# Reading a skewed bias table back from device memory without waiting for the copies that fill its other columns

## The chip, the cores and the metric

One Trainium2 chip, one core. The time is device microseconds of one execution. The engines are called TensorE (PE in the profile; its weight loads PEld), VectorE (DVE), ScalarE (ACT), GpSimd (POOL) and SyncE (SP, which here only issues copies).

## What is computed

The reference runs a stack on x of 8 x 512 tokens with 128 channels, in float32:

```
x = x + 0.5 * ffn0(layernorm(x))        # silu(x Wg) * (x Wu), then Wd; hidden 384
x = x + attn0(layernorm(x))             # 16 heads of 64, causal
x = x + 0.5 * ffn0(layernorm(x))
x = x + 0.5 * moe(layernorm(x))         # 8 experts, top 2, capacity
x = x + attn1(layernorm(x))             # 16 heads of 8, causal
x = x + 0.5 * moe(layernorm(x))
```

The change concerns the bias of the first attention. It is added to the scores before the softmax:

```
rel  = pos[None, :] - pos[:, None]
idx  = clip(rel + 16, 0, 32)
bias = rel_table[idx]                   # (512, 512, 16 heads)
scores = q k^T / 8 + bias;  scores = -inf above the diagonal
```

For all keys that lie 16 or more positions before the query the bias is the head's first table entry. Only a band along the diagonal differs.

## The kernel before, in words

The stages run one after the other, each a block in which every engine has its own list of instructions in written order; waits on semaphores join them. A block ends with barriers over all five engines, and SyncE takes part with the end of its own list.

`first_ffn` (the first feed-forward) also prepares constants of the attention, through the functions that `wide_constants` returns. Tokens go in 8 groups of 512. On TensorE each group passes transposes (L245), up products (L364 to L366) and a down product (L376). Beside the last groups it takes the second layer norm, whose results the attention reads from `XTh` and `XTl`: statistics and variances on VectorE (L198, L205, L207), a reciprocal square root by power on GpSimd (L212), a Newton step on VectorE (L218 to L226), normalising on ScalarE (L235), transposes on TensorE (L245), a high part on ScalarE (L250) and the remainder on VectorE (L254). This layer norm has four pieces of 8 tiles; `after.power(pool, h)`, `after.newton(dve, h)` and `after.normalise(act, g)` are its steps (instruction names `f1m...`, `f1yn`).

The bias table `bias` (a0bias) is [128 queries, 16 heads, 512 columns]. Columns 0 to 255 hold the head's first entry everywhere. Columns 256 to 511 hold the band; it is the same for every block of 128 queries, and the score code reads it with an offset (L1020). How it is made:

- `band` (L711, L713), ScalarE, groups g = 0 to 3: `rows`, one identical row of 257 values per partition and head.
- `skew_rows` on SyncE: `rows` go to device memory (L699) and come back (L703) with a partition step of 256 instead of 257 elements, so that each partition sees its row moved on by one. It ends with waits for the copy back and for the projection weights.
- `left` (L726), ScalarE, groups g = 4 to 7: fills columns 0 to 255, four heads at a time. It signals `left_ok`.
- `mask` (L739), GpSimd: waits for `sk_in` (the copy back), and writes -1e30 above the diagonal in the last 128 columns.

SyncE's list is the input loads, the constants' loads (`prep.load`), `skew_rows`, a wait for `made` (set by GpSimd by 28 us), and then 18 copies of the zero tile `blank` to device memory: 16 into the slots of both expert stages (L302), two into the spare rows of the sums (L305). They are first needed in the expert stages.

GpSimd's list around the change, in written order (L333 is `added`, which adds a bias row to 4 tiles of x once their rows are normalised):

```
after.power(pool, 2)
prep.mask(pool)
added(4)
added(5)
after.power(pool, 3)
added(6)
added(7)
```

VectorE takes in the last group: gated(7, 0), gated(7, 1), after.low(3), gated(7, 2), after.newton(2), add(6), then after.low(4), add(7) with the last variances, after.low(5), after.newton(3), after.low(6), after.low(7). Here low(g) is L254, add is L459. TensorE takes after.turn(4), down(7), and then the turns 5, 6 and 7; turn 4 waits for ScalarE's rows of group 4, which wait for newton(2).

`wide_attention` then takes 64 steps of a head pair; TensorE starts it with L830. In each step GpSimd multiplies the probabilities by the reciprocal sum (L819), two heads in turn.

Of the kernel before, what the change touches and what calls it, by code (L numbers as in the profile page):

```python
# [55 lines left out]
def program(nc, x_in, wq, wk, wv, wp, bp, table, wg0, wu0, wd0,  # L56
# [3 lines left out]
    def sbuf(ctx, name, shape, dt=F):  # L60
        return ctx.enter_context(nc.sbuf_tensor(name, shape, dt))
# [4 lines left out]
    def sems(ctx, tag, *names):  # L66

        made = [nc.alloc_semaphore(name=f"{tag}_{n}") for n in names]

        def clear():  # L70
            nc.clear_and_free_semaphores(made)
            nc.all_engine_barrier()  # L72
        ctx.callback(clear)
        return made
# [5 lines left out]
    with top:  # L80
# [587 lines left out]
        def wide_constants(ctx, tag, d, scale, q_w, k_w, v_w, p_w, p_bias, relative):  # L668
# [8 lines left out]
            def prepare(pre):  # L677
                w_sb = sbuf(pre, f"{tag}w", [P, 3, H * d])
                row = sbuf(pre, f"{tag}row", [P, C])
                rel = sbuf(pre, f"{tag}rel", [P, 33 * H])  # L680
                rows = sbuf(pre, f"{tag}rows", [P, H, BAND])
                q_in, k_in, v_in, r_in, p_in, q_ok, hi_ok, lo_ok, rows_ok, left_ok, mask_ok, sk_out, sk_in = sems(
                    pre, f"{tag}p", "q_in", "k_in", "v_in", "r_in", "p_in", "q_ok", "hi_ok", "lo_ok", "rows_ok", "left_ok",
                    "mask_ok", "sk_out", "sk_in")
                tab = rel[:].rearrange("p (j h) -> p h j", h=H)
                prep = Parts()
                prep.row = row

                def load(sp):
                    sp.dma_start(rel[:], relative.broadcast_to([P, relative.shape[1]])).then_inc(r_in, 16)  # L690
                    sp.dma_start(row[:], p_bias.broadcast_to([P, C])).then_inc(r_in, 16)
                    for i, (src, arrived) in enumerate(((q_w, q_in), (k_w, k_in), (v_w, v_in))):
                        sp.dma_start(w_sb[:, i, :], src).then_inc(arrived, 16)
                    sp.dma_start(wp_sb[:], p_w).then_inc(p_in, 16)

                def skew_rows(sp):

                    sp.wait_ge(rows_ok, 8)
                    sp.dma_start(skew.ap().rearrange("h p c -> p h c"), rows[:]).then_inc(sk_out, 16)  # L699
                    sp.wait_ge(sk_out, 16)  # L700
                    shifted = bass.AP(skew, 0, [[BAND - 1, P], [P * BAND, H], [1, BAND - 1]])
                    sp.wait_ge(left_ok, 4)
                    sp.dma_start(bias[:, :, S - BAND + 1:S], shifted).then_inc(sk_in, 16)  # L703
                    sp.wait_ge(sk_in, 16)
                    sp.wait_ge(p_in, 16)

                def band(act, k):

                    hs = slice(4 * k, 4 * k + 4)
                    act.wait_ge(r_in, 32)  # L710
                    nc.scalar.activation(rows[:, hs, :], tab[:, hs, 0:1].broadcast_to([P, 4, BAND]), ACT.Copy).then_inc(rows_ok, 1)  # L711
                    act.wait_ge(rows_ok, 2 * k + 1)
                    nc.scalar.activation(rows[:, hs, P - 16 + 1:P + 1], tab[:, hs, 1:17], ACT.Copy).then_inc(rows_ok, 1)  # L713

                def wait_row(pool):
                    pool.wait_ge(r_in, 32)

                def scale_query(pool):
                    pool.wait_ge(q_in, 16)
                    nc.gpsimd.tensor_scalar(w_sb[:, 0, :], w_sb[:, 0, :], scale, None, ALU.mult).then_inc(q_ok, 1)  # L720

                def left(act, k):

                    hs = slice(4 * k, 4 * k + 4)
                    act.wait_ge(r_in, 32)
                    nc.scalar.activation(bias[:, hs, 0:S - BAND + 1], tab[:, hs, 0:1].broadcast_to([P, 4, S - BAND + 1]),  # L726
                                         ACT.Copy).then_inc(left_ok, 1)

                def high(act, i):
                    act.wait_ge((q_ok, k_in, v_in)[i], (1, 16, 16)[i])  # L730
                    nc.scalar.activation(Wh[:, i, :], w_sb[:, i, :], ACT.Copy).then_inc(hi_ok, 1)

                def low(pool, i):
                    pool.wait_ge(hi_ok, i + 1)
                    nc.gpsimd.tensor_tensor(Wl[:, i, :], w_sb[:, i, :], Wh[:, i, :].bitcast(F), ALU.subtract).then_inc(lo_ok, 1)

                def mask(pool):
                    pool.wait_ge(sk_in, 16)
                    nc.gpsimd.affine_select(out=bias[:, :, S - P:S], in_=bias[:, :, S - P:S], compare_op=ALU.is_ge,  # L739
                                            fill=NEG, base=0, pattern=[[0, H], [-1, P]], channel_multiplier=1).then_inc(mask_ok, 1)  # L740

                prep.load, prep.skew_rows, prep.band = load, skew_rows, band
                prep.wait_row, prep.scale_query, prep.left, prep.high = wait_row, scale_query, left, high
                prep.low, prep.mask = low, mask
                return prep
# [1352 lines left out]
```

## Time and profile before

| | us |
|---|---|
| median of 3 runs | 1888.25 |
| lowest and highest run | 1885.0, 1889.15 |
| the profiled execution's own time | 1888.55 |
| its span | 1886.8 |

Busy time over the span: TensorE 1496.2 us (79%), VectorE 1270.1 (67%), ScalarE 1057.2 (56%), GpSimd 666.8 (35%). In rows in order of time, the first number is the start from the begin of the span, the second the time taken, and in brackets stands the idle time of the engine before the instruction with what ended it; "x8" are eight instructions merged. A copy's row on SyncE's queue is the time of its issue, not of its transfer. The granted clock is a share of TensorE's 2.4 GHz.

### The profile page before, as it was taken

What the parts mean: (1) busy time and instruction counts of PE and PEld (TensorE: products, weight loads), DVE (VectorE), ACT (ScalarE), POOL (GpSimd) and SP (SyncE); (2) the same over time, 40 slices, a digit from 0 to 9 for tenths busy, and PEclk for the clock granted to TensorE, in tenths of its full rate; (3) what the DMA queues carried; (4) which work ended last, traced back from release to release, by engine and by line L of the source; (5) the groups of instructions that cost most, each with busy time, mean ns of one, the idle gap of its engine ahead of it and who ended that gap; (6) DMA issues with size and microseconds to landing.
All of it is one profiled execution on the core that took longest, in us unless ns stands there. A gap on an engine that the chain in (4) does not pass through costs nothing. (4 is left out here: it accounts for less than half of the span.)

```text
span 1886.8 us, 31711 instructions
## 1 busy us (share of the span) xinstructions
PE 1496.2 (79%) x10754; PEld 1115.1 (59%) x10754; DVE 1270.1 (67%) x4929; ACT 1057.2 (56%) x2527; POOL 666.8 (35%) x784
## 2 busy tenths in 40 slices
PE   6759999999999999876416951699999999541595
PEld 5636767676767667565316941466666666331595
DVE  7637777777777776574733538699989999574252
ACT  6547676767677676421102410599999999410241
POOL 3325555545454545310563651000000000056365
PEclk9969999999999999988657975599999999865798
DMA  3350000000000000001113531000000000101252
GB/s 110 105 114 1 1 1 1 1 1 2 1 1 2 1 1 1 1 13 45 34 52 73 118 46 33 1 2 1 2 1 1 2 1 1 46 31 54 66 121 30
DMA packets 75647, 52.86 MB, mean 28 GB/s; under 512 B 6424, under 2 KB 69658, under 8 KB 75488
## 3 DMA queue, kind: packets, MB, share of 16 engines
q1 hardware_dynamic: 59184, 40.03, 7.6%
q0 software_dynamic: 15616, 10.23, 3.9%
q8 instruction: 86, 1.41, 0.3%
q14 instruction: 73, 0.60, 0.1%
q10 hardware_dynamic: 688, 0.59, 0.1%
HBM read 28.25 MB, written 26.26 MB: 29 GB/s over the span
## 5 line engine op out<-in xcount | busy, mean ns | idle before, releaser
L819 POOL TENSOR_TENSOR a0prob<-a0prob,a0inv 128x512 f32<-128x512 f32 (+3 forms) x512 | 349.8, 720 | 331.1 <-DVE a0inv L1025 331.1
L969 ACT ACTIVATE a0prob<-a0prob,a0nm 128x512 f32<-128x512 f32 (+3 forms) x512 | 281.7, 553 | 35.2 <-DVE a0nm L1018 35.0
L1441 ACT ACTIVATE a1prob<-a1prob,a1nm 128x384 f32<-128x384 f32 (+3 forms) x512 | 251.4, 554 | 7.7 <-DVE a1nm L1529 6.1
L1529 DVE CUSTOM_DVE_ANT_0 a1prob<-a1ps,a1bias 128x256 f32<-128x256 f32 (+3 forms) x512 | 227.9, 485 | 31.7 <-issue 31.7
L1018 DVE CUSTOM_DVE_ANT_0 a0prob<-a0ps,a0bias 128x512 f32<-128x512 f32 (+3 forms) x512 | 231.2, 482 | 1.1 <-issue 1.0
L1295 PE MATMUL a1pt<-ident,a1prob 128*128 128x128 f32 x1280 | 190.2, 283 | 20.4 <-DVE a1PT L1538 19.2
L863 PE MATMUL a0pt<-ident,a0prob 128*128 128x128 f32 x1280 | 180.6, 280 | 5.2 <-POOL a0prob L819 4.4
L1295 PEld LDWEIGHTS a1pt<-ident,a1prob 128*128 128x128 f32 x1280 | 142.7, 142 | 59.4 <-DVE a1PT L1538 35.2
L863 PEld LDWEIGHTS a0pt<-ident,a0prob 128*128 128x128 f32 x1280 | 140.6, 141 | 48.9 <-POOL a0prob L819 18.1
L1665 POOL MEMSET m2wg<- 128x128 f32 x1 | 0.2, 204 | 461.3 <-POOLq L72 461.3
L871 PE MATMUL a0pm<-a0PT,a0V 128*64 128x512 f32 (+3 forms) x1024 | 158.0, 445 | 0.0
L1031 DVE COPY a0PT<-a0pt 128x256 f32<-128x256 f32 (+1 forms) x256 | 136.8, 554 | 16.1 <-PE a0pt L863 16.1
L1538 DVE COPY a1PT<-a1pt 128x512 f32<-128x512 f32 (+1 forms) x192 | 114.9, 599 | 15.3 <-PE a1pt L1295 14.8
L974 ACT ACTIVATE a0PT<-a0pt 128x512 f32<-128x512 f32 x128 | 75.0, 586 | 76.5 <-PE a0pt L863 76.5
L871 PEld LDWEIGHTS a0pm<-a0PT,a0V 128*64 128x64 f32 x1024 | 65.0, 137 | 87.1 <-issue 45.8
L1448 ACT ACTIVATE a1PT<-a1pt 128x512 f32<-128x512 f32 x192 | 94.6, 519 | 21.2 <-PE a1pt L1295 18.4
L841 PE MATMUL a0ps<-a0Kh,a0Qh 64*128 64x512 f32 (+3 forms) x512 | 97.0, 375 | 0.7 <-DVE a0nm L1018 0.7
L969 ACT ACTIVATION_READ_ACCUMULATOR a0prob<-a0prob,a0nm 128x1 f32 x512 | 97.4, 190 | 0.0
L959 ACT ACTIVATE a0Qh<-a0pm 128x512 fp32r<-128x512 f32 x64 | 38.3, 599 | 93.0 <-PE a0pm L832 92.9
L1008 DVE TENSOR_TENSOR a0Ql<-a0pm,a0Qh 128x512 fp32r<-128x512 f32 x64 | 44.2, 691 | 59.7 <-ACT a0Qh L959 59.7
L1302 PE MATMUL a1pm<-a1PT,a1Vp 128*32 128x512 f32 (+3 forms) x1024 | 81.8, 438 | 3.3 <-DVE a1PT L1538 3.3
L841 PE MATMUL a0ps<-a0Kh,a0Ql 64*128 64x512 f32 (+3 forms) x512 | 83.3, 322 | 0.0
(391 smaller groups left out, 3471.8 us busy)
## 6 DMA issues: line engine op xcount, KB each, us to landing
m1w<-in_W SPq DMA_DIRECT2D x24, 256.0 KB, 3.6
m2w<-in_W SPq DMA_DIRECT2D x24, 256.0 KB, 3.7
slots<-blank SPq DMA_DIRECT2D x16, 330.0 KB, 7.1
m1in<-slots SPq DMA_DIRECT2D x8, 330.0 KB, 3.3
m2in<-slots SPq DMA_DIRECT2D x8, 330.0 KB, 3.3
skew<-a0rows SPq DMA_DIRECT2D x1, 2056.0 KB, 8.7
a0bias<-skew SPq DMA_DIRECT2D x1, 2048.0 KB, 8.5
summed<-x SPq DMA_DIRECT2D x1, 2048.0 KB, 8.9
```

What stands on the lines that cost most here:

```text
L819: c = nc.gpsimd.tensor_tensor(s, s, inv[n % 2][a][:, i:i + 1].broadcast_to([P, (i + 1) * P]), ALU.mult)
L841: s = nc.tensor.matmul(bank[:, at:at + w], x_[p][r, q], y_[p][r, 0:w], start=(j == 0), stop=(j == 2))
L863: t = nc.tensor.transpose(pt[bank][:, o:o + P], prob[n % 2][a][:, at:at + P], ident[:])
L871: m = nc.tensor.matmul(po[a * d:(a + 1) * d, j * P:S], V[:, j, (h + a) * d:(h + a + 1) * d], PT[a][:, KEYS[j]:KEYS[j] + S - j * P], start= ...
L969: nc.scalar.activation(s, s, ACT.Exp, bias=negmax[n % 2][a][:, i:i + 1], scale=-1.0, accum_out=total[n % 2][a][:, i:i + 1]).then_inc(exp_o ...
L1018: nc.vector.tensor_tensor_reduce(out=prob[n % 2][a][:, START[i]:START[i] + w], in0=bank[:, at:at + w], in1=bias[:, n % PAIRS * 2 + a, S - ...
L1031: nc.vector.tensor_copy(PT[a][:, KEYS[j]:KEYS[j] + w], pt[k % 2][:, 0:w]).then_inc(td_ok, 1)
L1295: t = nc.tensor.transpose(bank[:, o:o + P], prob[n % 2][a][:, at:at + P], ident[:])
L1441: nc.scalar.activation(s, s, ACT.Exp, bias=negmax[n % 2][a][:, i:i + 1], scale=-1.0).then_inc(exp_ok, 1)
L1448: nc.scalar.activation(PT[a][:, KEYS[j]:KEYS[j] + w], pt[k % 2][:, 0:w], ACT.Copy).then_inc(ta_ok, 1)
L1529: nc.vector.tensor_tensor_reduce(out=prob[n % 2][a][:, START[i]:START[i] + w], in0=bank[:, at:at + w], in1=bias[:, n % G4 * G4 + a, S - w: ...
L1538: nc.vector.tensor_copy(PT[a][:, KEYS[j]:KEYS[j] + w], pt[k % 2][:, 0:w]).then_inc(td_ok, 1)
```

## The change

The read back of the table no longer waits for `left_ok`. The semaphore is still signalled, and nobody else waits for it. The copy writes columns 256 to 511, `left` columns 0 to 255.

```diff
@@ -699,7 +699,6 @@
                     sp.dma_start(skew.ap().rearrange("h p c -> p h c"), rows[:]).then_inc(sk_out, 16)
                     sp.wait_ge(sk_out, 16)
                     shifted = bass.AP(skew, 0, [[BAND - 1, P], [P * BAND, H], [1, BAND - 1]])
-                    sp.wait_ge(left_ok, 4)
                     sp.dma_start(bias[:, :, S - BAND + 1:S], shifted).then_inc(sk_in, 16)
                     sp.wait_ge(sk_in, 16)
                     sp.wait_ge(p_in, 16)
```

## Rows read from the trace of the kernel before

**Rows 1.** Busy time by stretch; columns: stretch, length, busy us (instructions), granted clock, DMA share, GB/s.

```profile
core 0: us, PE busy (x) PEld busy (x) DVE busy (x) ACT busy (x) POOL busy (x), PEclk, DMA share, GB/s
...
84.00:100.00 16.00, 1.39 (x13) 1.15 (x12) 3.81 (x20) 2.61 (x6) 6.20 (x5) 0.61 0.96 263
```

**Rows 2.** SyncE's queue in order of time: start, us, line, copy.

```profile
46.15 0.38 SPq L699 DMA_DIRECT2D skew<-a0rows  x1
82.44 0.38 SPq L703 DMA_DIRECT2D a0bias<-skew  x1
90.91 17.53 SPq L302 DMA_DIRECT2D slots<-blank  x16
...
110.03 1.43 SPq L305 DMA_DIRECT2D out_y<-blank  x1
```

**Rows 3.** GpSimd in order of time, with the idle time before an instruction.

```profile
42.70 2.37 POOL L735 TENSOR_TENSOR a0Wl<-a0w,a0Wh 128x1024 fp32r<-128x1024 f32 x1
...
75.77 1.66 POOL L212 TENSOR_TENSOR f1mrs<-f1mve,half 128x8 f32<-128x8 f32 x1 [2.45 <-DVE f1mve L207]
91.04 2.01 POOL L739 TENSOR_SCALAR_AFFINE_SELECT a0bias<-a0bias 128x2048 f32<-128x2048 f32 x1 [13.61 <-DMA a0bias<-skew]
...
95.46 1.64 POOL L212 TENSOR_TENSOR f1mrs<-f1mve,half 128x8 f32<-128x8 f32 x1
```

**Rows 4.** VectorE in order of time, at and around the Newton steps.

```profile
44.08 1.01 DVE L218 TENSOR_TENSOR f1mt<-f1mrs 128x8 f32<-128x8 f32 x1
...
78.75 0.16 DVE L218 TENSOR_TENSOR f1mt<-f1mrs 128x8 f32<-128x8 f32 x1
...
87.14 0.17 DVE L207 TENSOR_SCALAR f1mve<-f1mmv 128x8 f32<-128x8 f32 x1
...
97.13 0.17 DVE L218 TENSOR_TENSOR f1mt<-f1mrs 128x8 f32<-128x8 f32 x1 [9.23 <-POOL f1mrs L212]
...
104.96 0.69 DVE L254 TENSOR_TENSOR XTl<-f1tp,XTh 128x512 fp32r<-128x512 f32 x1 [2.64 <-ACT XTh L250]
```

**Rows 5.** ScalarE in order of time, the end of the feed-forward.

```profile
79.76 1.65 ACT L235 ACTIVATE f1yn<-x,f1mshift,f1mrstd 128x128 f32<-128x128 f32 x4 [1.77 <-DVE f1mshift L226]
81.31 1.04 ACT L726 ACTIVATE a0bias<-a0rel 128x1024 f32<-128x1024 f32 x1
...
82.73 1.64 ACT L235 ACTIVATE f1yn<-x,f1mshift,f1mrstd 128x128 f32<-128x128 f32 x4
```

**Rows 6.** TensorE in order of time, the attention's first matmul.

```profile
114.28 0.76 PE L830 MATMUL a0pm<-XTh,a0Wh 128*128 128x512 f32 x1 [9.98 <-PEq L72]
```

**Rows 7.** SyncE's barrier instructions between 111 and 112.1 us: duration in ns, first and last start.

```profile
L72 SPq DRAIN  x1: 7/7/7, 111.9 to 111.9; - x1
```

**Rows 8.** Copies of the page: line or tensors, queue, count, KB each, us from issue to landing.

```profile
slots<-blank SPq DMA_DIRECT2D x16, 330.0 KB, 7.1
...
skew<-a0rows SPq DMA_DIRECT2D x1, 2056.0 KB, 8.7
a0bias<-skew SPq DMA_DIRECT2D x1, 2048.0 KB, 8.5
```

**Rows 9.** Busy time while the rows go out; columns as in rows 1.

```profile
47.00:53.00 6.00, 5.82 (x37) 4.88 (x36) 4.42 (x14) 4.61 (x12) 1.29 (x1) 1.00 1.03 326
```

**Rows 10.** Busy time and granted clock early in the attention; columns as in rows 1.

```profile
116.00:120.00 4.00, 4.00 (x14) 3.16 (x14) 1.38 (x2) 2.53 (x5) 0.00 (x0) 0.73 0.01 3
...
126.00:136.00 10.00, 7.96 (x39) 5.79 (x40) 4.49 (x21) 6.48 (x20) 5.46 (x8) 0.66 0.01 2
...
136.00:146.00 10.00, 10.00 (x75) 6.81 (x74) 7.95 (x33) 7.59 (x24) 5.47 (x8) 1.00 0.00 0
```

**Rows 11.** GpSimd in order of time, the first three head pairs of the attention.

```profile
127.84 5.46 POOL L819 TENSOR_TENSOR a0prob<-a0prob,a0inv 128x512 f32<-128x512 f32 x8 [23.37 <-DVE a0inv L1025]
139.14 5.47 POOL L819 TENSOR_TENSOR a0prob<-a0prob,a0inv 128x512 f32<-128x512 f32 x8 [5.83 <-DVE a0inv L1025]
148.67 5.47 POOL L819 TENSOR_TENSOR a0prob<-a0prob,a0inv 128x512 f32<-128x512 f32 x8 [4.06 <-DVE a0inv L1025]
```

**Rows 12.** Queue of instructions, from the page: packets, MB, share of 16 engines.

```profile
q8 instruction: 86, 1.41, 0.3%
```

## The prediction

> **What bounds the kernel now.** I asked first for busy time and granted clock by stretch. From 84 to 100 us TensorE works 1.39 of 16 us, its granted clock sinks to a mean of 0.61 of full speed, and the DMA engines are 96% busy [rows 1]: a hole between the first feed-forward and the first attention. Then SyncE's queue in order of time [rows 2]. It sends the sheared rows out at 46.15, but issues the read back only at 82.44, and after that no copy until 90.91: in the program's order the read back waits for `left_ok`, and everything behind it for `sk_in`. Sixteen copies of `blank` (17.53 us of queue, 1.10 each where the lone issue at 82.44 took 0.38) and two more end at 110.03 + 1.43 = 111.46 us.
>
> Next GpSimd in order of time [rows 3]. The mask at 91.04 sat idle for 13.61 us until the copy back landed. Behind it on the same engine, in written order, stand two row additions and the reciprocal square root of the last piece, at 95.46. VectorE shows who waits for that [rows 4]: the variances were ready at 87.14 + 0.17 = 87.31, the Newton step began at 97.13. From there the tail runs as a chain, ScalarE's normalising, TensorE's transposes, ScalarE's high part, to VectorE's last remainder, 104.96 + 0.69 = 105.65 [rows 4]. The attention's first matmul starts at 114.28 [rows 6].
>
> So two waits lie on top of each other. The arithmetic of the stage ends at 105.65, 5.81 us before SyncE's queue does. The first DRAIN of the barrier comes at 111.9, 0.4 us after SyncE's last issue and 6.2 after the last arithmetic [rows 7]. So it was SyncE that held the barrier at 111.9, and the 2.4 us from there to 114.28 are the barriers themselves.
>
> **The change, part by part.** It removes one wait. No instruction and no byte is added.
>
> *The read back.* Issued at 46.15, the rows need 8.7 us to land, so `sk_out` passes at 54.85; the read back needs 8.5 us [rows 8]. It can be issued at about 54.9 and lands at 63.5, not at 91. Both terms are hidden: GpSimd reaches the mask only at 77.43.
>
> *SyncE's queue.* `p_in` and `made` are long fulfilled. The eighteen `blank` copies take 111.46 - 90.91 = 20.6 us of queue; started at 63.5 they end at 84.1. SyncE then no longer ends the stage, with some 14 us in hand. They move under busy engines. The cost I take for that is zero: while the rows went out (47 to 53) the DMA engines were 103% busy and TensorE still worked 5.82 of 6 us [rows 9].
>
> *GpSimd's queue.* After the square root at 75.77, ending 77.43, the mask runs at once, 2.01 us, to 79.44 [rows 3]. The two additions behind it wait for ScalarE's rows: group 4 ends at 79.76 + 1.65 = 81.41, group 5 at 82.73 + 1.64 = 84.37 [rows 5]; the two took from 93.05 to 95.46 before, 1.2 each, so the second ends near 85.6, before the variances at 87.31. The last square root then starts at 87.39, not 95.46: 8.07 us earlier. That is what the compute chain gains, if nothing else moves.
>
> *What the mask now runs beside.* It meets VectorE's Newton step of the third piece, whose first instruction starts at 78.75 [rows 4], inside 77.43 to 79.44. The nearest row: the same two-input instruction at 44.08 took 1.01 us in place of about 0.16, ending at 45.09, just as GpSimd's 2.37 us operation from 42.70 did (45.07) [rows 3, 4]. Copied here it ends at 79.44, not 78.91: 0.53 us later. Lower bound: zero, if a one-input mask doesn't block it. Upper bound: the whole 2.01 us, if the mask began just before it. I take 0.53, since the positions are known. It is on the path: ScalarE's normalise had waited 1.77 us for this step [rows 5], TensorE turns the result ahead of the last down product, and that product feeds the variances at 87.14. The Trainium skill, "SBUF — State Buffer", section "Who interferes with whom", says that a VectorE instruction with two SBUF inputs and a GpSimd one that reads SBUF exclude each other for the whole instruction. The row at 44.08 agrees. It speaks against this change; without it the sum would be 0.5 us better.
>
> *The sum.* The last remainder ends at 105.65 - 8.07 + 0.53 = 98.1. The DRAIN, taken 0.4 later as behind SyncE, is at 98.5, not 111.9: 13.4 us. The first matmul comes at 114.28 - 13.4 = 100.9. The stage ends 13.4 us sooner although the compute chain moved by 7.5 only, since both waits had the same source. After that the attention stage runs 10.00 us of 10 on TensorE [rows 10], and nothing of the later work depends on when it started, so all of it moves by 13.4. What is late next is the compute chain itself, by 14 us over SyncE.
>
> The profiled execution took 1888.55 us (span 1886.8), 0.3 above the median 1888.25. The sum gives 1888.55 - 13.4 = 1875.15 on it; against the median, 1888.25 - 13.4 = 1874.85, given as 1874.9.
>
> *The clock.* The mean of 0.61 over 84 to 100 is 12.5 of 16 us at half speed (0.61 = 1 - 0.5 x 0.78): TensorE's clock fell to 1.2 GHz near 87.5, once it had run out of work, and 0.73 over 116 to 120 [rows 10] puts its return to 2.4 GHz near 118.2, some 4 us into the attention. Both ends move with the work, so I take zero. A second fall comes early in the attention: the mean over 126 to 136 is 0.66 of full speed, then 1.00 [rows 10]. I can't say from the rows whether it repeats when the stage starts elsewhere. Its price: GpSimd's starts are 127.84, 139.14, 148.67, so the step with the fall is 11.30 against 9.53, 1.8 us [rows 11]. If TensorE was the bound throughout, about 6.8 of those 10 us were at half speed (0.66 = 1 - 0.5 x 0.68), worth at most 3.4. So from -3.4 (no fall) to +3.4 (one more, or one twice as long).
>
> **Rivals.**
> (a) *Only the compute term comes.* If SyncE's queue drained so slowly beside busy engines that it again ended the stage, the gain would shrink. It decides from 34.6 us of queue in place of 20.6. Doubled, to 41.2, it ends at 104.7: gain 6.8, 1881.5 us. Against it: copies beside busy engines moved 326 GB/s, and those beside idle ones in the gap 263 [rows 1, 9]. 2%.
> (b) *The clock moves.* No second fall in the attention: 1871.5 to 1873.1. A longer one: 1876.7 to 1878.3. For it: the fall in [rows 10] comes while TensorE works 7.96 of 10 us. 20%, both sides together.
> (c) *Slower: code loading behind the blank copies.* Queue 8 moved 86 packets, 1.41 MB, so 16 KB each [rows 12], all of it instructions. In 64 to 84 us four engines work and need code while a `blank` copy lands 7.1 us after its issue [rows 8]. If a fetch waits as long, a stall of up to 7.1 us a time falls on TensorE or VectorE, and both chains behind it. It decides from 13.4 us, so from two such stalls; with three, 21.3 - 13.4 = 7.9 slower: 1896.2. Against it: 47 to 53 us had the same load and TensorE lost 0.18 us. One partial stall of 3 us gives 1877.9. Over 13.4: 2%; a few us: 6%. The Trainium skill, "Runtime: NRT & Kernel Launch", section "Instruction fetch mechanics", has the sequencer fetch 16 KiB blocks by its own queue ahead of need; the packets' size agrees, and by it this rival fails, as by the row at 47 to 53.
> (d) *The wait isn't what holds the read back.* Then nothing moves: 1888.3. The ends fit too well: `left`'s last copy, ScalarE at 81.31 + 1.04 = 82.35, and the issue at 82.44 [rows 2, 5]. 1%.
>
> **How the numbers follow.** Forecast 1874.9, with 69% for it as it stands. The range takes the clock's -3.4 and 0.5 for a median of few runs below; above, the clock's +3.4 and 1.2 of a small stall: 1871.0 to 1879.5. Its sum on the path could miss by the mask's bounds, from +0.53 to -1.48, which lies within. It leaves out (a), the large stalls, (d), and something for what I haven't seen. A measurement of this kernel can tell about 0.2%, 3.8 us, from no change; every case but (c) at its worst and (d) is past it. Faster 0.96, same 0.02, slower 0.02.
>
> **What would show it.** Right: the read back issued near 55, `blank` from about 63.5 to 84.1; the mask at 77.4 with no idle time ahead; the Newton step's first instruction at 78.75 taking 0.7 us, not 0.16; the last square root near 87.9; first DRAIN near 98.5 by VectorE; first attention matmul near 100.9. Wrong: a SyncE queue that ends after 98, "issue" idle time on TensorE or VectorE between 64 and 88, or a different number of slow-clock stretches in the attention.

## The result and the profile after

The changed kernel takes 1876.34 us (median of 4 runs, 1874.59 to 1877.1), the kernel before 1888.45 (4 runs, 1885.0 to 1889.15): a ratio of 0.9938, 95% interval 0.9921 to 0.9955. That is 12.1 us less by the medians; 13.4 were forecast. Two later comparisons of the same pair gave 0.9931 (0.9915 to 0.9948) and 0.9924 (0.9910 to 0.9938). By the ratios the three give 11.7, 13.0 and 14.4 us, so these times don't tell 12.1 from 13.4; what fell short of 13.4 is read from the profiles below. The profiled execution took 1875.81 us, span 1874.1.

SyncE's queue after the change, in order of time, answers to [rows 2]:

```profile
46.20 0.38 SPq L699 DMA_DIRECT2D skew<-a0rows  x1
55.08 0.38 SPq L702 DMA_DIRECT2D a0bias<-skew  x1
63.44 18.58 SPq L302 DMA_DIRECT2D slots<-blank  x16
...
83.44 1.68 SPq L305 DMA_DIRECT2D out_y<-blank  x1
```

The read back is issued at 55.08, once the rows have landed (54.9 forecast), and not at 82.44. The zero copies follow at 63.44, and the queue ends at 83.44 + 1.68 = 85.12 (84.1 forecast), no longer at 111.46.

GpSimd in order of time, to be read beside [rows 3], where the mask had 13.61 us of idle time ahead of it:

```profile
75.83 1.66 POOL L212 TENSOR_TENSOR f1mrs<-f1mve,half 128x8 f32<-128x8 f32 x1 [2.45 <-DVE f1mve L207]
77.44 2.02 POOL L738 TENSOR_SCALAR_AFFINE_SELECT a0bias<-a0bias 128x2048 f32<-128x2048 f32 x1
...
85.01 1.27 POOL L333 TENSOR_TENSOR x<-x,a0row 128x512 f32<-128x512 f32 x1 [1.69 <-ACT f1yn L235]
87.95 1.65 POOL L212 TENSOR_TENSOR f1mrs<-f1mve,half 128x8 f32<-128x8 f32 x1 [1.68 <-DVE f1mve L207]
```

The mask follows the square root at once, and the last square root starts at 87.95, not at 95.46. VectorE in order of time, beside [rows 4]:

```profile
78.80 0.68 DVE L218 TENSOR_TENSOR f1mt<-f1mrs 128x8 f32<-128x8 f32 x1
...
87.70 0.17 DVE L207 TENSOR_SCALAR f1mve<-f1mmv 128x8 f32<-128x8 f32 x1
...
89.64 0.17 DVE L218 TENSOR_TENSOR f1mt<-f1mrs 128x8 f32<-128x8 f32 x1 [1.17 <-POOL f1mrs L212]
...
97.46 0.69 DVE L254 TENSOR_TENSOR XTl<-f1tp,XTh 128x512 fp32r<-128x512 f32 x1 [2.64 <-ACT XTh L250]
```

The first instruction of the Newton step takes 0.68 us in place of 0.16, as it sits beside the mask: it ends at 79.48, the mask at 79.46. The variances come at 87.70, 0.56 later than before. The last remainder ends at 98.15 in place of 105.65. Then TensorE, beside [rows 6]:

```profile
100.84 0.77 PE L829 MATMUL a0pm<-XTh,a0Wh 128*128 128x512 f32 x1 [4.05 <-PEq L72]
```

The attention starts at 100.84 in place of 114.28: 13.44 us sooner, 13.4 forecast. The first DRAIN, the instruction with which each engine enters the barrier, is on SyncE at 98.4, 0.3 after VectorE's last remainder, beside [rows 7]:

```profile
L72 SPq DRAIN  x1: 7/7/7, 98.4 to 98.4; - x1
```

Busy time by stretch (length, busy us of TensorE, weight loads, VectorE, ScalarE, GpSimd, then granted clock, DMA share, GB/s), the second line beside [rows 1], the others beside [rows 10]:

```profile
64.00:84.00 20.00, 16.95 (x111) 14.46 (x110) 13.94 (x43) 13.68 (x27) 7.82 (x6) 1.00 1.16 242
84.00:100.00 16.00, 4.03 (x25) 2.98 (x23) 5.31 (x23) 5.90 (x14) 5.44 (x4) 0.66 0.33 77
106.00:107.00 1.00, 1.00 (x5) 0.77 (x5) 0.00 (x0) 0.60 (x1) 0.00 (x0) 0.94 0.00 0
116.00:118.00 2.00, 0.69 (x7) 0.23 (x4) 0.74 (x2) 1.41 (x6) 2.00 (x5) 0.59 0.04 8
122.00:124.00 2.00, 2.00 (x19) 1.78 (x18) 1.07 (x9) 0.79 (x4) 0.00 (x0) 0.71 0.00 0
126.00:136.00 10.00, 10.00 (x73) 6.33 (x69) 7.98 (x32) 7.66 (x22) 5.47 (x8) 1.00 0.00 0
```

From 64 to 84 us the DMA engines are now busy where they had been idle. The granted clock comes back to full in the 107th microsecond (0.94 from 106 to 107 means near 106.1): 5.3 us into the attention. Before it took 3.9. The second fall is at 116.4 to 123.2 (0.59 and 0.71). In the kernel before the same stretches by single microseconds put the return at 118.1 (0.93 from 118 to 119) and the second fall at 128.4 to 135.2 (0.69 from 128 to 129, 0.90 from 135 to 136), 6.8 us long as well. Those three moments moved by 12.0 us each, while the work under them moved by 13.4. GpSimd's starts, beside [rows 11], show how much of the gain was lost again:

```profile
115.04 5.47 POOL L818 TENSOR_TENSOR a0prob<-a0prob,a0inv 128x512 f32<-128x512 f32 x8 [18.07 <-DVE a0inv L1024]
126.65 5.47 POOL L818 TENSOR_TENSOR a0prob<-a0prob,a0inv 128x512 f32<-128x512 f32 x8 [6.14 <-DVE a0inv L1024]
136.18 5.47 POOL L818 TENSOR_TENSOR a0prob<-a0prob,a0inv 128x512 f32<-128x512 f32 x8 [4.06 <-DVE a0inv L1024]
```

The first is 12.80 us sooner than before, the second and third 12.49. So 0.64 us went in the first head pair and 0.31 in the second. From there to the last head pair nothing more is lost: GpSimd's last start of the attention, before and after, is still 12.52 apart.

```profile
779.87 5.46 POOL L819 TENSOR_TENSOR a0prob<-a0prob,a0inv 128x512 f32<-128x512 f32 x8 [3.35 <-DVE a0inv L1025]
```

```profile
767.35 5.47 POOL L818 TENSOR_TENSOR a0prob<-a0prob,a0inv 128x512 f32<-128x512 f32 x8 [3.35 <-DVE a0inv L1024]
```

The start of the second feed-forward's first VectorE instruction tells the rest; before, after, and in a second profile of the changed kernel (e4 below), which had a span of 1869.4:

```profile
802.86 1.64 DVE L117 BATCH_NORM_STATS2 f2nst<-x 128x6 f32<-128x128 f32 x8 [0.84 <-PEq L72]
```

```profile
790.99 1.64 DVE L117 BATCH_NORM_STATS2 f2nst<-x 128x6 f32<-128x128 f32 x8 [0.84 <-PEq L72]
```

```profile
787.35 1.64 DVE L117 BATCH_NORM_STATS2 f2nst<-x 128x6 f32<-128x128 f32 x8 [0.84 <-PEq L72]
```

The attention, from its first matmul to there, lasted 688.6 us before, 690.2 after and 686.6 in the second profile (100.73 to 787.35). The instructions are the same in all three. Between the two profiles of one and the same kernel its length differs by 3.5 us.

The granted clock from the last head pair to the end of the attention, before, after and in e4:

```profile
779.00:803.00 24.00, 17.45 (x116) 12.01 (x116) 6.42 (x20) 3.24 (x10) 5.46 (x8) 0.93 0.00 1
```

```profile
766.00:791.00 25.00, 18.66 (x120) 13.24 (x118) 6.76 (x20) 3.72 (x12) 5.47 (x8) 0.86 0.00 1
```

```profile
766.00:788.00 22.00, 14.95 (x114) 11.22 (x112) 5.97 (x20) 2.39 (x8) 5.46 (x8) 1.00 0.00 1
```

So there is a third fall: 3.4 us at half speed before, 6.8 after, none in e4. GpSimd's last start lies 22.99 us ahead of the second feed-forward before, 23.64 after and 21.33 in e4, so this end accounts for the other 0.65 us of the 1.57. Between 140 and 760 us the granted clock is 1.00 in all three. In all, the attention spent some 14.1 us at half speed before, 18.9 after and 10.6 in e4, in the same order as its lengths.

### The profile page after: what moved, and what is told of

The parts are those of the page before. It is cut to its first block and busy times, and to the rows that moved or that the text cites. A ratio compares the mean times of both kernels' runs of the same rounds, so it can differ in the third digit from the quotient of the medians.

```text
span 1874.1 us, 31710 instructions
## 1 busy us (share of the span) xinstructions
PE 1495.9 (80%) x10754; PEld 1114.8 (59%) x10754; DVE 1270.9 (68%) x4929; ACT 1057.8 (56%) x2527; POOL 668.2 (36%) x784
## 5 line engine op out<-in xcount | busy, mean ns | idle before, releaser
L1874 POOL DMA_INDIRECT summed<-m1res,m1token x40 | 61.8, 1544 | 58.7 <-DVE m1res L2027 44.9
```

## The experiments

**Which wait was worth what.** Theory: two followers of the removed wait were late, SyncE's queue, which held the barrier, and GpSimd's list, which held the arithmetic. The queue's end lay over the other's. Rival A: only GpSimd's wait counts. Rival B: only the queue counts. Three versions keep the wait for `left_ok` and move one follower, or both, out from behind it. The changed kernel ran beside them.

e1, the zero copies moved ahead of the wait, in `skew_rows` (`zeros` is the wait for `made` and the loops of L299 to L306, which are gone from behind it):

```diff
                     shifted = bass.AP(skew, 0, [[BAND - 1, P], [P * BAND, H], [1, BAND - 1]])
+                    zeros()
                     sp.wait_ge(left_ok, 4)
```

> Kernel before, its wait for left_ok kept; only the 18 blank copies move ahead of that wait, so SyncE's queue ends at about 82.8 (the read back's issue) plus its landing, 90.9. The mask still waits until 91.0. My theory (SyncE's queue held the barrier over the compute chain): the arithmetic still ends at 105.7, first DRAIN at 106.0 in place of 111.9, so 5.9 us faster, about 1882.5. Rival A (GpSimd's wait is all that counts, the queue's end is hidden): 1888.4. Rival B (the wait's whole worth lies in the queue): 13 us faster, 1875.

Measured 1882.06 us (6 runs) against 1889.11, ratio 0.9967 (0.9954 to 0.9979): 6.2 us faster by the ratio. SyncE's last two issues, in order of time:

```profile
78.82 1.71 SPq L305 DMA_DIRECT2D out_y<-blank  x1
82.24 0.36 SPq L706 DMA_DIRECT2D a0bias<-skew  x1
```

and VectorE's last remainder:

```profile
105.44 0.69 DVE L254 TENSOR_TENSOR XTl<-f1tp,XTh 128x512 fp32r<-128x512 f32 x1 [2.64 <-ACT XTh L250]
```

The arithmetic ends at 106.13, 0.5 later than before, as the mask started 0.5 later, and the first DRAIN is at 106.4 in place of 111.9. With the queue out of the way the barrier waits for the arithmetic alone.

e2, the mask moved behind the last addition:

```diff
                         after.power(pool, 2)
-                        prep.mask(pool)
...
                         added(7)
+                        prep.mask(pool)
```

> Kernel before, its wait for left_ok kept; only GpSimd's mask moves behind its last addition, so the last square root starts near 87.4 and the last remainder ends near 97.6. My theory: SyncE's queue still ends at 111.5 and holds the barrier, first DRAIN at 111.9, no change (within 1 us of 1888.4). Rival A: 8 us faster, 1880.4.

Measured 1889.46 us (10 runs), ratio 1.0006 (0.9996 to 1.0016): nothing. The last remainder and SyncE's last issue, in order of time:

```profile
96.74 0.69 DVE L254 TENSOR_TENSOR XTl<-f1tp,XTh 128x512 fp32r<-128x512 f32 x1 [2.64 <-ACT XTh L250]
```

```profile
111.45 1.79 SPq L305 DMA_DIRECT2D out_y<-blank  x1
```

The arithmetic is 8.2 us earlier, at 97.43, and waits some 16 us for a queue that ends at 113.24. That is 1.8 us later than before, since the eighteen copies took 22.6 us here and not 20.6; the DRAIN is at 113.7, and why the queue was slower was not tried. The time is the same all the same, because the attention of this execution lasted 687.1 us and not 688.6: its second clock fall was missing (granted clock 1.00 from 122 to 787). Rival A falls: GpSimd's wait alone was worth nothing.

e3, both moves:

> Kernel before with both moves, the wait for left_ok still there and the read back still issued at 82.4. My theory: last remainder at 97.6, mask from 96.4 to 98.4, first DRAIN near 98.7: the same 13 us at the barrier as the change gives, and about 1876. If the wait itself cost something beyond its two followers, it stays above 1878.

Measured 1874.83 us (4 runs), ratio 0.9925 (0.9909 to 0.9942). First DRAIN at 98.6, first matmul 100.97. The last remainder ends at 97.47, so here the late mask, which ends at 98.25, holds the barrier. GpSimd's last square root and mask, in order of time:

```profile
87.28 1.65 POOL L212 TENSOR_TENSOR f1mrs<-f1mve,half 128x8 f32<-128x8 f32 x1 [1.67 <-DVE f1mve L207]
...
96.24 2.01 POOL L742 TENSOR_SCALAR_AFFINE_SELECT a0bias<-a0bias 128x2048 f32<-128x2048 f32 x1
```

So the whole gain comes with the wait still in place and the read back still issued at 82.27. The wait cost nothing by itself. The queue's move alone gave the barrier 5.5 us, the mask's alone none (it came 1.8 later, with the slower queue), both together 13.3, since the second of two limits on one barrier pays nothing until the first is gone. Rival B falls with e1.

e4, the changed kernel beside the three:

> The changed kernel, beside the three others on the same chip: 12 to 13 us below the kernel before, 1876; first DRAIN 98.4, first attention matmul 100.8. Both theories alike; it is the measure for the other three.

Measured 1874.71 us (4 runs), ratio 0.9931. First DRAIN 98.3, first matmul 100.73.

**The mask beside VectorE.** e5 takes the changed kernel and moves the mask to where VectorE has no instruction with two inputs from SBUF:

```diff
                         added(2)
+                        prep.mask(pool)
                         added(3)
                         after.power(pool, 2)
-                        prep.mask(pool)
```

> The changed kernel with GpSimd's mask between its additions of groups 2 and 3 (about 68.0 to 70.1), where VectorE has no instruction with two inputs from SBUF. My theory (the mask holds back the Newton step at 78.8 by 0.52 us, on the path): that step's first instruction takes 0.16 us again, the last remainder ends 0.5 us sooner, at 97.6, first attention matmul at 100.3 in place of 100.8. Rival (the delay is hidden): first matmul stays at 100.8. The total moves by no more than the granted clock does between executions.

VectorE in order of time:

```profile
78.79 0.16 DVE L218 TENSOR_TENSOR f1mt<-f1mrs 128x8 f32<-128x8 f32 x1
...
96.94 0.69 DVE L254 TENSOR_TENSOR XTl<-f1tp,XTh 128x512 fp32r<-128x512 f32 x1 [2.64 <-ACT XTh L250]
```

0.16 us again, the last remainder ends at 97.63 and not at 98.15, the first matmul is at 100.33. The 0.52 us on the path are shown. The total was 1872.32 us (4 runs), 2.4 below e4, more than 0.5 can explain. Its profile has no second clock fall in the attention (granted clock 0.95 over 102 to 142 us, 0.86 in the first profile of the changed kernel), which is how rival (b) of the prediction would look.

e10, the same kernel once more, with the changed kernel beside it:

> The changed kernel with the mask moved only, again, beside the other two on the same chip. My theory: 0.5 us below the changed kernel, from the barrier, plus or minus what the clock does (a median within 2 us of it). If the move itself were worth the 2.4 us that lay between it and the changed kernel in different calls: 2 us or more below again.

1876.17 us (6 runs), and e11, the changed kernel beside it:

> The changed kernel, the measure for the other two: about 1875; its first DRAIN at 98.4 and its mask as in its first profile. Its low-clock stretches early in the attention may lie elsewhere, by which its span moves by up to 5 us between executions, as it did between 1874.1 and 1869.4.

1875.6 us (6 runs, 1870.03 to 1877.21), ratio to before 0.9924. The median of the moved mask is 0.6 us above it here. So the total can't show a gain of 0.5, and the 2.4 us of the first time weren't the move's. The profiles say why. In e10 and e11 the clock sank once inside the first feed-forward, and the first matmul came at 101.82 and 102.37 (e11's DRAIN at 100.0, where 98.4 was expected). The mask's half microsecond is there all the same: the Newton step's first instruction takes 0.16 us in e10 and 0.68 in e11, and the matmuls are 0.55 apart. The stretch of e10:

```profile
64.00:84.00 20.00, 17.49 (x102) 14.72 (x101) 12.76 (x42) 12.69 (x25) 7.44 (x6) 0.91 1.13 226
```

Nine per cent of full clock lost over 20 us: 3.6 us at half speed, and the stage ends 1.5 us later than in e5. Whether the copies beside busy engines take part in that is open. Of the eleven profiles that have them there, three show the fall (e8, e10, e11) and eight do not; the two without them (the kernel before, e2) don't show it either, which is too few to tell.

**The copies beside busy engines.** They were costed at nothing. The stretch 64 to 84 in the kernel before and in e5, whose copies lie under it:

```profile
64.00:84.00 20.00, 17.49 (x116) 14.98 (x115) 13.46 (x43) 14.23 (x29) 4.51 (x4) 1.00 0.02 2
```

```profile
64.00:84.00 20.00, 17.50 (x116) 14.99 (x115) 13.54 (x43) 14.21 (x29) 7.82 (x6) 1.00 1.09 213
```

DMA share 0.02 against 1.09, TensorE 17.49 against 17.50, VectorE 13.46 and 13.54, ScalarE 14.23 and 14.21. No engine lost time. (The changed kernel's own 16.95 is the Newton step's half microsecond, which moved work past 84: e4, e6 and e7, with the mask in the same place, have 16.96 or 16.97.) Two kernels add more copies of 330 KB, to a scratch tensor, behind the eighteen, 8 in e6 and 16 in e7:

```diff
+                        for e in range(8):
+                            sp.dma_start(spare[e * CAP:(e + 1) * CAP, :].rearrange("(j p) c -> p j c", p=P),
+                                         blank[:]).then_inc(blanked, 16)
```

> The changed kernel with 8 more blank copies of 330 KB (to a scratch tensor) behind the 18, so that SyncE's queue ends near 85.1 + 8 x 1.16 = 94.4, still ahead of VectorE's last remainder at 98.2. My theory: first DRAIN stays at 98.4, total as the changed kernel (within 1.5 us). Rival (copies beside busy engines cost something by their volume, 8/18 more of it): TensorE, VectorE or ScalarE lose time before 98.2 and the DRAIN moves.

e6: 1874.83 us (4 runs), ratio 0.9919 (0.9902 to 0.9936). The eight took 10.89 us of queue, which ended at 97.99; the DRAIN is at 98.4, the first matmul at 100.81. 144% of the copies, and the same time. But the arithmetic of this execution ended at 97.91, not at 98.15, so queue and arithmetic ended together, and the first matmul came 2.90 us behind the last remainder where it comes 2.69 behind it in the changed kernel: the queue already held the barrier, by some 0.2 us. The DRAIN did not wait for the copies to land, which they do 7.3 us after their issue.

> The changed kernel with 16 more blank copies, so that SyncE's queue ends near 85.1 + 16 x 1.16 = 103.7, past the arithmetic. My theory: first DRAIN near 104.1, 5.7 us later than in the changed kernel, total 5 to 6.5 us above it (about 1881). Rival (the barrier doesn't wait for the queue's issue): no change against the changed kernel.

e7: 1888.1 us (10 runs), ratio to before 0.9989 (0.9979 to 0.9998). Here a size was off: I had 1.16 us a copy, and it was 1.45. SyncE's last issues:

```profile
86.74 1.66 SPq L306 DMA_DIRECT2D out_y<-blank  x1
88.45 23.23 SPq L309 DMA_DIRECT2D spare<-blank  x16
```

and TensorE's first matmul of the attention:

```profile
114.50 0.76 PE L833 MATMUL a0pm<-XTh,a0Wh 128*128 128x512 f32 x1 [17.68 <-PEq L72]
```

The queue ends at 111.68, where it ended before the change (111.46). The DRAIN is at 112.1, the matmul at 114.50, and the time is nearly that of the kernel before, although GpSimd, VectorE and the mask are as in the changed kernel. A late queue alone puts the DRAIN back by 13.7 us, so the point from which it decides is the end of the arithmetic, 98, where e6 lies.

**The clock across the stage's end.** e8 and e9 keep TensorE busy with matmuls of 512 columns whose results nobody reads (e9 has 4 in the last place, and the mask where e5 has it):

```diff
                         down(GROUPS - 1)
+                        def warm(n):
+                            for _ in range(n):
+                                nc.tensor.matmul(pg[0][:], wh[:, 0, 0:P], XTh[:, 0:512], start=True, stop=True)
                         after.turn(pe, GROUPS - 3)
+                        warm(22)
                         after.turn(pe, GROUPS - 2)
+                        warm(6)
                         after.turn(pe, GROUPS - 1)
+                        warm(10)
```

> The changed kernel with 38 matmuls of 512 columns whose result nobody reads, on TensorE between and behind the last three transposes of the first feed-forward, to keep its clock up over the stage's end. If the clock stays at 2.4 GHz: the last two groups of transposes take 0.6 us in place of 1.12, the attention starts at full clock, which saves about 1 us ahead of the barrier and 1.3 to 2.6 behind it: about 3 us below the changed kernel, 1872. Rival (the clock falls all the same, or the filling matmuls take 0.43 us each and delay the transposes): no gain, up to 4 us slower than the changed kernel.

e8: 1873.59 us (4 runs), ratio 0.9912 (0.9896 to 0.9929). The attention began at full clock (0.47 us a matmul, at 102.31), but this execution had lost 1.5 us to a fall in the feed-forward, and the ten filling matmuls ended at 99.65 and held the barrier themselves. The clock fell at 103.7, was back at 107.2, and didn't fall again before 140.

> The changed kernel with the mask between the additions of groups 2 and 3, and with 32 matmuls whose result nobody reads on TensorE between and behind its last transposes (22, 6 and 4, so that they end before VectorE's last remainder). If both gains stand: first DRAIN near 97.0 (0.5 from the mask, about 1 from transposes at full clock), the attention starts at full clock, total 1871 to 1872, 3 us below the changed kernel. If the clock takes back elsewhere what it is given here: 1873.5 to 1875, no better than with the mask moved alone.

e9: 1872.02 us (4 runs, 1871.46 to 1872.29), ratio 0.9912 (0.9898 to 0.9927), beside 1875.6 and 1876.17 for e11 and e10. TensorE in order of time:

```profile
91.73 0.66 PE L245 MATMUL f1po<-ident,f1yn 128*128 128x128 f32 x4 [1.54 <-ACT f1yn L235]
...
94.61 0.66 PE L245 MATMUL f1tp<-ident,f1yn 128*128 128x128 f32 x4 [0.83 <-ACT f1yn L235]
95.02 1.17 PE L400 MATMUL f1pg<-XTh,f1wh 128*128 128x512 f32 x4
99.32 0.77 PE L839 MATMUL a0pm<-XTh,a0Wh 128*128 128x512 f32 x1 [3.13 <-PEq L72]
```

The transposes took 0.66 us in place of 1.12, the DRAIN is at 96.9, and the first matmul at 99.32, 1.5 sooner than in the changed kernel. Against expectation the attention still began at half speed (0.77 us a matmul). The granted clock over 102 to 142 was 0.96 there, 0.86 in the changed kernel's profile. That isn't shown to come from the filling: e5, which has none, had 0.95, the second fall being absent in both, and its profiled execution was as fast (1872.02 us against 1872.16). What the profile shows of the filling is 1.0 us ahead of the barrier, 99.32 against e5's 100.33. It has the lowest median of all versions: 3.6 us below the changed kernel beside it. The intervals of their ratios to before, 0.9898 to 0.9927 and 0.9910 to 0.9938, overlap, so against the changed kernel the gain is likely and not settled. That it beats the kernel before is.

## Why the prediction was right, and where it was off

- *The read back at 54.9, landing at 63.5*: issued at 55.08, and the zero copies began at 63.44. Right.
- *SyncE's queue from 63.5 to 84.1, hidden*: 63.44 to 85.12, 1.0 us more of queue than forecast, and hidden. In other executions it ended up to 3.6 us later (88.70 in e5), still 9 us ahead of the arithmetic.
- *That the queue held the barrier*: shown both ways, by e1 (queue out: DRAIN 106.4) and e7 (queue late again: 112.1).
- *The last square root 8.07 us earlier, less 0.53 for the mask*: 7.51 measured, 95.46 to 87.95. The lock on the Newton step was forecast at 0.53, was 0.52, and went away when the mask did (e5). So what the row at 44.08 showed held for a one-input mask too. By the rule of the Trainium skill, "SBUF — State Buffer", section "Who interferes with whom", GpSimd's side needs only to read SBUF to exclude VectorE's two-input instruction; the 0.68 us beside the mask agree.
- *First matmul at 100.9*: 100.84.
- *All later work moves by 13.4, the clock by zero*: this step missed. The start of the second feed-forward moved by 802.86 - 790.99 = 11.87, the profiled time by 1888.55 - 1875.81 = 12.7, the medians by 12.1. I had allowed 3.4 us either way for the clock early in the attention. The step that failed is "both ends move with the work, so I take zero". What the profiles showed in its place: the clock's return came 5.3 and not 3.9 us into the attention (0.64 us lost in the first head pair), the second fall came over other work (0.31 in the second), and the third, at the attention's end, which the prediction does not mention, lasted 6.8 and not 3.4 us (0.65 in the last). That is the 1.6 us given back by the attention's end; that each part is the clock's doing is read from where it falls and not from an experiment. Behind the attention 0.8 came back, by 12.7 at the end of the spans. The sign isn't fixed: e4's attention was 3.5 us shorter than that of the first profile and 2.0 shorter than that before. So a time near the forecast owes something to luck: the barrier's 13.4 is the part that was predicted, and the clock can move what is measured by as much as the range allowed. The prediction's sign for it, a different number of slow stretches, stayed silent in the first profile, as there were three before and after and only their lengths changed.
- *Rival (c), code behind the copies*: no stall. e6 had 8 copies more and ended alike.
- *Rival (a)*: I had put the deciding point at 34.6 us of queue. In e7 it took 47.0, from 64.72 to 111.68, and decided; in e6 it took 33.5, from 64.49 to 97.99, and just did, by some 0.2 us. The deciding point lay a little lower than put, as the copies started 1.0 us later than forecast and the arithmetic ended at 97.91.

## What to carry to other kernels

When one wait has several followers, ask of each where it ends and what ends last without it. Here the wait cost nothing itself; a queue of zero copies and one engine's list behind it cost 13.4 us together; taking the copies alone away gave 5.5, and taking the engine's list alone away gave nothing. Copies that nobody needs soon belong ahead of a wait or under busy engines, where 330 KB each cost nothing until their issue outlasted the arithmetic. Price a step where it will run and not where it ran: the mask was free in the gap and took 0.5 us off the path's gain beside VectorE's two-input instruction.

## What the runs showed that was not expected

- The granted clock's falls early in the attention don't follow the work exactly. They moved by 12.0 us where the work moved by 13.4, and two profiles of one kernel had the attention 690.2 and 686.6 us long. A fall at the attention's end lasted 3.4 us before, 6.8 after and was absent in e4; the second fall was absent in e2 and e5.
- In three of the profiles (e8, e10, e11) the clock also sank for 3.4 us inside the first feed-forward, with TensorE busy, which put the stage's end 1.5 us later. A gain of 0.5 us can be read in a trace in that stage, and not in a median of few runs.
- 330 KB copies to a scratch tensor took 1.36 us (e6) and 1.45 us (e7) of SyncE's queue each, those to the slots 1.16 to 1.29 in the executions with busy engines. Why stays open.
